# A block's one-hot on the vector engine: one broadcast comparison, or four comparisons with a scalar per partition

## The chip, the cores and the metric

The kernel runs on one core of one Trainium2 chip. The core has a matrix engine (PE, with its weight loads shown as PEld), a vector engine (DVE), a scalar engine (ACT), a general engine (POOL), and a queue engine (SP). Each works through its own program in order, and they meet at semaphores. The metric is the device time of one execution in microseconds (us), the median over the runs.

## What is computed

A graph layer, a four-layer linear-attention mixer and a slice-attention block over 6250 nodes of 256 features. The change lies in the graph layer. For every edge the layer weighs the features of its `dst` node by an exponential and adds them up per `src` node:

```python
def _L0_gnn_ref(x, idx, elem, Ws, bs, aw, ab):
    feats = jnp.einsum('nd,hdo->hno', x, Ws) + bs[:, None, :]
    ...
    src, dst = (idx[0], idx[1])
    score = a_s[:, src] + a_d[:, dst] + aw_e[:, None] * elem[None, :] + ab[:, None]
    w = jnp.exp(-jax.nn.relu(score / 20.0))
    dst_f = feats[:, dst]
    seg = lambda vals: jax.ops.segment_sum(vals, src, num_segments=N)
    pooled = jax.vmap(lambda wi, fi: seg(wi[:, None] * fi))(w, dst_f)
    row_sum = jax.vmap(lambda wi: seg(wi))(w)
    out = pooled / row_sum[:, :, None]
```

There are 100000 edges. The mixer (layer norms, linear attention, feed-forward with 1024 inner features, four layers) takes most of the matrix work.

## The kernel before

The nodes are worked on in 50 tiles of R = 125 rows, in 13 groups of up to four tiles. The mixer's layers run over the groups. In the first part of the program the edges are sorted by the tile of their `src` node, by vector and general engine beside the first layer, and written to DRAM as records. In the middle part the records are read in 220 blocks (NB) of 512 slots, as TE = 4 columns of 128 slots; each half of a block (two columns) belongs to one tile of nodes.

A list `order`, made once when the program is built, names the stages (`up`, `down`, `attend`, `keys`, `edge`, `edge_half` and so on), and every engine walks the same list and does its own part of each stage. Items `edge k` and `edge_half k` are put between the mixer's stages at equal distances of planned matrix time. Since a block's work is spread over several items, block j is dealt with like this:

- POOL gathers the block's 512 feature rows from the table in DRAM by four indirect DMAs, one for each column (L804), three items ahead.
- DVE makes the transposed one-hot of the block in `edge_half j` (`one_hot_T`, L1249), which PE needs for the scores in `edge j+2` (L1848).
- DVE sums PE's scores (L1491), adds the gathered part (L1255), ACT takes relu and exponential, and DVE multiplies the gathered features by the weights (`weigh`, L1239) in `edge j+3`.
- DVE makes the one-hot of the block in `edge_half j+3` (`one_hot`, L1243): for each slot (partition) and column, 125 values that are 1 where the slot's row number within its tile is the position, else 0. The buffers are `oh_ring`, NO = 2 of them, and the semaphore is `oh_set`.
- PE takes that one-hot as weights and the weighed features as moving data in `edge j+5` (L1859, in two halves, each of two products), and DVE adds the two sums to the accumulator (`acc`, L1503).

Around the change the order on DVE in a pair of items is thus: L1491, two L1503, L1255, L1239, two loads of tile numbers into registers (L1511), L1249, L1243, then whatever the mixer has there. On PE the score products of item k (L1848) wait until DVE has done the first L1503 of item k-1, because both use the same bank:

```python
if k > 2:
    e.wait_ge(e_done[0], k - 2)
```

`row` holds the row number of every slot, 880 columns, written once before the blocks; `iota_row` holds 0 to 124 in every partition, made at the start. Both lie in the core's buffer memory and start at partition 0.

Of the kernel before, what the change touches and what calls it, by code (L numbers as in the profile page):

```python
# [6 lines left out]
ALU, ACT, AX = mybir.AluOpType, mybir.ActivationFunctionType, mybir.AxisListType  # L7
P = 128


def build_program(nc, x, src, dst, edge_weight, Ws, bs, aw, ab, Wq, Wk, Wv, Wo, bo, ln1_g, ln1_b, W1, b1, W2, b2,
# [13 lines left out]
    R = 125  # L25
# [18 lines left out]
    TE = 4  # L44
# [270 lines left out]
    with ctx:  # L315
# [6 lines left out]
        iota_row = sb("iota_row", [P, R])  # L322
# [32 lines left out]
        NG, NO, NR = 6, 2, 6  # L355
# [25 lines left out]
        bc = lambda ap, shape: ap.to_broadcast(shape)  # L381
# [60 lines left out]
        node, row = arena[:, 0:SLOTS], arena[:, SLOTS:2 * SLOTS]  # L442
# [3 lines left out]
        oh_ring = [arena[:, ga + i * TE * R:ga + (i + 1) * TE * R] for i in range(NO)]  # L446
# [90 lines left out]
        oh_set, ohT_set, sc_set, p_set = sem("oh_set"), sem("ohT_set"), sem("sc_set"), sem("p_set")  # L537
# [525 lines left out]
        def _(e):  # L1063
# [8 lines left out]
            def full(n):  # L1072

                e.wait_ge(v_full, n + 1)
                return bank_v[n % NV]
# [164 lines left out]
                    .then_inc(p_set, 1)  # L1240

            def one_hot(j):
                e.tensor_tensor(oh_ring[j % NO].rearrange("p (t r) -> p t r", t=TE),  # L1243
                                bc(iota_row[:, :].unsqueeze(1), [P, TE, R]),
                                bc(row[:, TE * j:TE * j + TE].unsqueeze(2), [P, TE, R]), ALU.is_equal).then_inc(oh_set, 1)

            def one_hot_T(j):
                e.wait_ge(*rows_in(j))
# [27 lines left out]
            for i in range(P // DH):  # L1276
                o = e.memset(bd32[i * DH:(i + 1) * DH, i * DH:(i + 1) * DH], 1.0)
# [23 lines left out]
            for item in order:  # L1301
                stage, *at = item
                n = v_at[item]
                if stage == "slice_setup":
                    q, = at
                    b = full(n)
                    for i in range(2):
# [6 lines left out]
                        o = e.tensor_scalar(to, to, rtemp[0:3, h:h + 1], None, ALU.mult)  # L1314
# [23 lines left out]
                elif stage == "keys" and at[2] == KC - 1:  # L1338
# [3 lines left out]
                    for c in range(KC):  # L1342
                        e.wait_ge(a_full, na + c + 1)
                        o = e.tensor_reduce(mg[:, c:c + 1], bank_a[(na + c) % NA][:, 0:cols_of(s)], AX.X, ALU.max)  # L1344
# [9 lines left out]
                elif stage == "queries":  # L1354
                    l, s, i = at
# [24 lines left out]
                elif stage == "context" and at[2] == KC - 1:  # L1380
# [11 lines left out]
                    else:  # L1392
                        for c in range(KC):
                            o = e.scalar_tensor_tensor(kh[:, c * D:(c + 1) * D], kh[:, c * D:(c + 1) * D],
                                                       kstate["al"][:, c:c + 1], b[:, c * D:(c + 1) * D], ALU.mult,
                                                       ALU.add)
                        o.then_inc(v_done, 1)
                elif stage == "finish":
# [4 lines left out]
                    for c in range(KC):  # L1403
                        o = e.tensor_scalar(kh[:, c * D:(c + 1) * D], kh[:, c * D:(c + 1) * D], rs[:, c:c + 1], None,
                                            ALU.mult)
                    o.then_inc(kh_set, 1)
                    b = full(n)
                    for c in range(KC):
                        o = e.tensor_tensor(ctxT[:, c * P:(c + 1) * P], b[:, c * P:(c + 1) * P], bd32[:, :], ALU.mult)
                    o.then_inc(v_done, 1)  # L1410
                elif stage == "attend":
                    l, s, i = at
# [25 lines left out]
                elif stage == "down" and at[2] % 2 and at[3]:  # L1438
                    l, s, i, _ = at
# [11 lines left out]
                elif stage == "edges":  # L1451
# [9 lines left out]
                    for k in range(3):  # L1461
                        o = e.tensor_copy(a3[:, :, k, :], av)
# [9 lines left out]
                elif stage == "rows":  # L1472
                    e.wait_ge(a_done, a_end("rows"))
                    for k in range(3):
                        for to, of in zip(by_chunks(ew_parts[k]), by_chunks(ewT)):
                            o = e.tensor_copy(to, of)
                        if k < 2:
                            step(o)
                            for to, of in zip(by_chunks(ew_parts[k]), by_chunks(ewT)):
                                o = e.tensor_tensor(of, of, to, ALU.subtract)  # L1480
                            step(o)
                    o.then_inc(ew_set, 1)
                elif stage == "edge":
# [6 lines left out]
                    if 2 <= k <= NB + 1:  # L1490
                        o = e.tensor_reduce(sc_of(k).rearrange("p (t h) -> p t h", h=HG),  # L1491
                                            ps_as.rearrange("p (t k h) -> p t h k", t=TE, k=3), AX.X, ALU.add)
# [20 lines left out]
                elif stage == "edge_half":  # L1513
# [6 lines left out]
                    if k >= 3:  # L1520
                        one_hot(k - 3)
# [50 lines left out]
                elif stage == "tokens":  # L1572
# [11 lines left out]
                    for q, i, rows in halves:  # L1584
                        t = e.tensor_scalar(half(part(tok, q), i), bfx[rows, (2 * q + i) * 64:(2 * q + i + 1) * 64],
                                            norm[rows, q:q + 1], None, ALU.mult)
                    step(t)
                    for q, i, rows in halves:
                        b, o = full(n + q), half(part(tok, q), i)
                        t = e.scalar_tensor_tensor(o, half(b, i), rn[rows, q:q + 1], o, ALU.mult, ALU.add)  # L1590
# [4 lines left out]
                    for i in range(2):  # L1595
                        rows = slice(i * 64, (i + 1) * 64)
                        t = e.tensor_copy(lv[rows], bv[rows, :, i * 64:(i + 1) * 64])
# [7 lines left out]
                    for i in range(2):  # L1605
                        rows = slice(i * 64, (i + 1) * 64)
                        t = e.tensor_tensor(pv[rows, :, i * 64:(i + 1) * 64], lv[rows],
                                            bc(lst[rows].unsqueeze(2), [64, PAIRS, G]), ALU.mult)
# [386 lines left out]
```

## Time and profile before

| | |
|---|---|
| median of 3 runs | 3390.44 us |
| the runs | 3378.61 to 3392.93 us |
| span of the profiled execution | 3482.0 us |
| the page's own time beside the span | none given; the profile shows the span alone |
| PE busy in the span | 3221.5 us (93%) |
| DVE busy | 2347.5 us (67%) |
| POOL busy | 2056.9 us (59%) |
| L1243 (the one-hot) | 220 instructions, 147.2 us |

The profiled execution is longer than the runs (3482.0 against 3390.44 us), so durations come from it and are set against its span; the runs give the level. Busy times overlap between engines, so a share of busy time is no share of the end time. Some records of matrix products are missing from the trace, which shows as waits for "remote" or "another core or an unknown queue" on this single core. In the rows below a line such as "L1243 DVE TENSOR_TENSOR arena<-iota_row,arena 128x500 f32 x220 | 147.2, 669" is: source line, engine, operation, what is written from what, shape, count, busy us in all, mean ns of one.

### The profile page before, as it was taken

The numbers are of one execution on the slowest core, as the hardware profiler recorded it, in microseconds if no ns is written. First come the engines' busy times: TensorE is split into PE (matmuls) and PEld (weight loads), VectorE is DVE, ScalarE is ACT, GpSimd is POOL, SyncE is SP. The second block draws the span as 40 slices with busy tenths as digits, with TensorE's granted clock in tenths as the row PEclk, the third lists the DMA queues.
The fourth block names the chain that finished last, engine by engine and source line by source line (L and its number), as shares of the span: only waits on it lengthen the run. The fifth ranks groups of instructions, "written<-read, shape, count | busy, mean of one in ns | idle before, by whom it ended". The sixth has DMA issues, their size and how long they took to land.

```text
span 3482.0 us, 43961 instructions
## 1 busy us (share of the span) xinstructions
PE 3221.5 (93%) x13869; PEld 2325.5 (67%) x13869; DVE 2347.5 (67%) x6155; ACT 1184.5 (34%) x2126; POOL 2056.9 (59%) x1776
## 2 busy tenths in 40 slices
PE   8888999999899999999889899898999998999989
PEld 6665667777677777767566666576666666665668
DVE  7998888854454555545677777676666666769951
ACT  3443333333233333323333334243342424422320
POOL 3330577777777777777377677773777777711100
PEclk9999999999999999999999999899999999999999
DMA  3422122222322222322355454454455555422125
GB/s 115 144 96 78 37 50 44 49 49 43 81 47 47 49 50 44 76 55 58 101 136 141 130 138 136 125 141 138 134 152 143 147 147 146 132 82 71 69 101 174
DMA packets 226182, 339.26 MB, mean 97 GB/s; under 512 B 51501, under 2 KB 179755, under 8 KB 225702
## 3 DMA queue, kind: packets, MB, share of 16 engines
q0 software_dynamic: 67840, 119.33, 16.2%
q1 hardware_dynamic: 119502, 162.08, 14.4%
q10 hardware_dynamic: 38616, 55.04, 5.0%
q8 instruction: 118, 1.93, 0.2%
q14 instruction: 106, 0.87, 0.1%
HBM read 248.16 MB, written 87.29 MB: 96 GB/s over the span
## 4 chain that ended last, share of the span: by engine, by line
PE 63%; DVE 21%; issue 5%; another core or an unknown queue 5%; POOL 2%; ACT 2%; DMA 1%; DVEq 1%; ACTq 0%; SPq 0%
PE bank_v L1817 16%; PE bank_a L1804 16%; PE bank_e L1859 8%; PE bank_v L1749 4%; PE bank_a L1721 3%; PE bank_v L1792 3%; PE bank_a L1643 3%; PE bank_v L1709 3%; PE bank_v L1967 2%; POOL arena L804 2%; DVE acc L1503 1%; DVE st L1080 1%; DVEq L1511 1%; DVE arena L1243 1%
## 5 line engine op out<-in xcount | busy, mean ns | idle before, releaser
L804 POOL DMA_INDIRECT arena<-gather_table,arena x880 | 954.7, 1085 | 456.2 <-issue 247.4
L846 POOL DMA_INDIRECT edge_records<-acc x800 | 969.3, 1212 | 402.9 <-issue 402.9
L1817 PE MATMUL bank_v<-W_sb,gT 128*125 128x256 f32 x3200 | 747.1, 385 | 18.3 <-issue 13.7
L1804 PE MATMUL bank_a<-hT,W_sb 128*128 128x500 f32 (+1 forms) x1664 | 716.1, 578 | 13.8 <-issue 12.3
L1817 PEld LDWEIGHTS bank_v<-W_sb,gT 128*125 128x125 f32 x3200 | 602.7, 191 | 122.0 <-issue 26.1
L1804 PEld LDWEIGHTS bank_a<-hT,W_sb 128*128 128x128 f32 x1664 | 317.4, 194 | 326.2 <-issue 307.2
L1859 PE MATMUL bank_e<-arena 128*125 128x260 f32 x1760 | 467.9, 410 | 5.6 <-issue 3.1
L881 ACT ACTIVATE gT<-bank_a,cols 128x500 f32<-128x500 f32 (+1 forms) x416 | 274.2, 661 | 466.1 <-PE bank_a L1804 375.1
L1859 PEld LDWEIGHTS bank_e<-arena 128*125 128x125 f32 x1760 | 327.5, 197 | 57.8 <-issue 7.7
L881 ACT ACTIVATE hT<-bank_a,cols 128x500 f32<-128x500 f32 (+1 forms) x208 | 145.6, 747 | 491.5 <-PE bank_a L1643 378.2
L1239 DVE TENSOR_TENSOR arena<-arena 128x1024 f32<-128x1024 f32 x220 | 268.3, 1220 | 0.0
L1441 DVE TENSOR_TENSOR xs<-bank_v,xs 125x512 f32<-125x512 f32 x100 | 68.9, 689 | 264.6 <-PE bank_v L1817 201.8
L1503 DVE TENSOR_TENSOR acc<-acc,bank_e 125x260 f32 x440 | 184.9, 420 | 91.1 <-PE bank_e L1859 31.8
L1025 ACT ACTIVATE esc<-esc 128x16 f32<-128x16 f32 x220 | 46.9, 213 | 486.8 <-DVE esc L1255 262.6
L1344 DVE TENSOR_REDUCE kst<-bank_a 128x1 f32<-128x500 f32 (+1 forms) x104 | 66.3, 655 | 200.5 <-PE bank_a L1721 191.3
L1749 PE MATMUL bank_v<-h,ek 125*128 125x256 f32 x800 | 184.8, 383 | 3.3 <-ACT ek L881 2.3
L1721 PE MATMUL bank_a<-hT,Wqkv 128*128 128x500 f32 (+1 forms) x416 | 180.8, 575 | 5.3 <-ACT hT L881 4.2
L1709 PE MATMUL bank_v<-Wqkv,hT 128*125 128x256 f32 x800 | 182.7, 380 | 0.2 <-issue 0.2
L1709 PEld LDWEIGHTS bank_v<-Wqkv,hT 128*125 128x125 f32 x800 | 150.7, 189 | 38.9 <-issue 18.3
L856 POOL TENSOR_TENSOR acc<-acc,b_rows 125x1024 f32<-125x1024 f32 (+1 forms) x13 | 29.5, 2272 | 237.4 <-DVE h L1107 123.0
L1749 PEld LDWEIGHTS bank_v<-h,ek 125*128 125x128 f32 x800 | 151.4, 191 | 26.2 <-DVE gT L1364 3.8
L881 ACT ACT_TABLE_LOAD x126 | 161.7, 1283 | 15.3 <-issue 10.2
(292 smaller groups left out, 4366.1 us busy)
## 6 DMA issues: line engine op xcount, KB each, us to landing
residual<-xs SPq DMA_DIRECT2D x60, 500.0 KB
xs<-residual SPq DMA_DIRECT2D x58, 500.0 KB
arena<-edge_rows ACTq DMA_DIRECT2D x220, 125.0 KB
queries<-qT_out SPq DMA_DIRECT2D x48, 500.0 KB
qT_in<-queries ACTq DMA_DIRECT2D x39, 500.0 KB
arena<-gather_table,arena POOLq DMA_INDIRECT x880
edge_records<-acc POOLq DMA_INDIRECT x800
slice_weights<-arena SPq DMA_DIRECT2D x12, 1000.0 KB, 5.0
```

Source lines behind the costliest of these rows:

```text
L804: e.indirect_dma_start(g_of(j)[:, i, :], None, table_d, bass.IndirectOffsetOnAxis(ap=node[:, TE * j + i:TE * j + i + 1].bitcast(I32), axis ...
L846: e.indirect_dma_start(rec_d, bass.IndirectOffsetOnAxis(ap=pos_i[:, f:f + 1], axis=0), r3[:, f, :], None).then_inc(d_rec, 16)
L881: e.activation(to, of, func, **k).then_inc(a_done, 1)
L1239: e.tensor_tensor(gf, gf, bc(g[:, :, HG * DG:ROW].unsqueeze(3), [P, TE, HG, DG]), ALU.mult)\
L1503: e.tensor_tensor(to, to, ps_sum[h], ALU.add).then_inc(e_done[h], 1)
L1643: o = e.transpose(b[:, i * R:(i + 1) * R], X[:, i, c * P:(c + 1) * P], ident[0:R, 0:R])
L1709: o = e.matmul(b[0:R, i % 2 * D:(i % 2 + 1) * D], hv[:, k, i * R:(i + 1) * R], W[:, k, 0:D], start=k == 0, stop=k == KC - 1)
L1721: o = e.matmul(b[:, 0:n], W[:, k, D + c * P:D + (c + 1) * P], hv[:, k, 0:n], start=k == 0, stop=k == KC - 1)
L1749: o = e.matmul(b[:, c * D:(c + 1) * D], ek[:, a:a + P], h1[:, i * D:(i + 1) * D], start=i == 0, stop=i == tiles(s) - 1)
L1804: o = e.matmul(b[:, 0:n], W[:, k, f * P:(f + 1) * P], hv[:, k, 0:n], start=k == 0, stop=k == KC - 1)
L1817: o = e.matmul(b[0:R, i % 2 * D:(i % 2 + 1) * D], gv[:, f, i * R:(i + 1) * R], W2_sb[:, f * D:(f + 1) * D], start=f == 0, stop=f == FB - 1)
L1859: o = e.matmul(ps_sum[h], oh_ring[j % NO][:, i * R:(i + 1) * R], g_of(j)[:, i, :], start=i == TH * h, stop=i == TH * (h + 1) - 1)
```

## The change

The one comparison of two inputs that are both broadcast (`iota_row` along the columns, `row` along the 125 positions) becomes four comparisons, one for each column, each of `iota_row` with one number per partition as scalar. The values written are the same, in the same places. Only the last of the four reports to `oh_set`.

```diff
             def one_hot(j):
-                e.tensor_tensor(oh_ring[j % NO].rearrange("p (t r) -> p t r", t=TE),
-                                bc(iota_row[:, :].unsqueeze(1), [P, TE, R]),
-                                bc(row[:, TE * j:TE * j + TE].unsqueeze(2), [P, TE, R]), ALU.is_equal).then_inc(oh_set, 1)
+                for i in range(TE):
+                    o = e.tensor_scalar(oh_ring[j % NO][:, i * R:(i + 1) * R], iota_row[:, :],
+                                        row[:, TE * j + i:TE * j + i + 1], None, ALU.is_equal)
+                o.then_inc(oh_set, 1)
```

DVE's program in the middle of the blocks, before, where one item's one-hot is followed at once by the next item (`esc` are scores, `arena` holds gathered rows and one-hots):

```order
L1239 TENSOR_TENSOR arena<-arena 128x4x256
L1511 TENSOR_LOAD tids
L1511 ISA x2
L1511 TENSOR_LOAD tids
L1511 ISA x2
L1249 TENSOR_SCALAR arena<-arena,iota_part 125x512
L1243 TENSOR_TENSOR arena<-iota_row,arena 128x500
L1491 TENSOR_REDUCE esc<-bank_e 128x16
L1503 ISA
L1503 TENSOR_TENSOR acc<-acc,bank_e 125x260
```

The same place after the change, where every line number behind L1242 is one higher:

```order
L1239 TENSOR_TENSOR arena<-arena 128x4x256
L1512 TENSOR_LOAD tids
L1512 ISA x2
L1512 TENSOR_LOAD tids
L1512 ISA x2
L1250 TENSOR_SCALAR arena<-arena,iota_part 125x512
L1244 TENSOR_SCALAR arena<-iota_row,arena 128x125 x4
L1492 TENSOR_REDUCE esc<-bank_e 128x16
L1504 ISA
L1504 TENSOR_TENSOR acc<-acc,bank_e 125x260
```

Nothing else moves on DVE, and the programs of the other engines keep their instructions and their order.

## Rows read from the trace of the kernel before

**Rows 1.** The page: the span, and busy time, share and instructions by engine

```profile
span 3482.0 us, 43961 instructions
...
PE 3221.5 (93%) x13869; PEld 2325.5 (67%) x13869; DVE 2347.5 (67%) x6155; ACT 1184.5 (34%) x2126; POOL 2056.9 (59%) x1776
```

**Rows 2.** Busy time by engine in the stretch of the blocks

```profile
core 0: us, PE busy (x) PEld busy (x) DVE busy (x) ACT busy (x) POOL busy (x), PEclk, DMA share, GB/s
1712.00:3066.00 1354.00, 1216.89 (x5466) 882.01 (x5467) 958.09 (x2407) 511.73 (x932) 930.73 (x856) 0.95 0.49 136
```

**Rows 3.** The chain of work from 1700 to 3070 us, by line

```profile
by line: PE bank_e L1859 20.0%; PE bank_v L1817 12.3%; another core or an unknown queue 11.9%; PE bank_a L1804 11.4%; issue 8.5%; POOL arena L804 5.7%; DVE acc L1503 3.3%; DVEq L1511 2.7%; PE bank_v L1792 2.5%; DVE arena L1243 2.2%; PE bank
```

**Rows 4.** Who waited for whom, 1712 to 3066 us: in total, times, longest

```profile
DVE esc L1491 <- remote: 120.4, 41, 8.0
...
PE bank_e L1848 <- DVE acc L1503: 47.2, 24, 10.9
...
DVE esc L1255 <- DMA arena<-gather_table,arena: 3.2, 3, 1.5
```

**Rows 5.** Groups of DVE's instructions, 1712 to 3066 us

```profile
L1239 DVE TENSOR_TENSOR arena<-arena 128x1024 f32<-128x1024 f32 x220 | 268.3, 1220 | 0.0
...
L1243 DVE TENSOR_TENSOR arena<-iota_row,arena 128x500 f32<-128x500 f32 x220 | 147.2, 669 | 0.8 <-issue 0.8
L1249 DVE TENSOR_SCALAR arena<-arena,iota_part 125x512 bf16<-125x512 bf16 x219 | 81.3, 371 | 20.1 <-issue 18.2 <-DVE st L1103 0.3
```

**Rows 6.** DVE in order of time, one block: start, us, what

```profile
2005.14 1.22 DVE L1239 TENSOR_TENSOR arena<-arena 128x1024 f32<-128x1024 f32 x1
2006.27 0.35 DVE L1249 TENSOR_SCALAR arena<-arena,iota_part 125x512 bf16<-125x512 bf16 x1
2006.54 0.67 DVE L1243 TENSOR_TENSOR arena<-iota_row,arena 128x500 f32<-128x500 f32 x1
```

**Rows 7.** DVE in order of time, another block, with four scalar operations in a row

```profile
2046.06 0.66 DVE L1243 TENSOR_TENSOR arena<-iota_row,arena 128x500 f32<-128x500 f32 x1
2046.65 1.37 DVE L1107 TENSOR_SCALAR h<-xs,st 125x256 f32<-125x256 f32 x4
2047.94 0.19 DVE L1491 TENSOR_REDUCE esc<-bank_e 128x16 f32<-128x48 f32 x1
```

**Rows 8.** DVE in order of time: operations with one scalar per partition, elsewhere

```profile
32.48 0.24 DVE L1314 TENSOR_SCALAR acc<-acc 3x64 f32<-3x64 f32 x1
32.65 0.46 DVE L1311 TENSOR_SCALAR arena<-bank_v,acc 128x64 f32<-128x64 f32 x2
...
302.76 0.62 DVE L1404 TENSOR_SCALAR kh<-kh,kst 128x256 f32<-128x256 f32 x2
...
3364.98 2.11 DVE L1585 TENSOR_SCALAR gT<-W_sb,Wqkv 64x64 f32<-64x64 f32 x8
```

**Rows 9.** Single lines: duration in ns, minimum/median/maximum

```profile
L1404 DVE TENSOR_SCALAR kh<-kh,kst x8: 340/351/406, 302.8 to 2388.9; 128x256 f32<-128x256 f32 x8
...
L1249 DVE TENSOR_SCALAR arena<-arena,iota_part x220: 337/349/590, 1711.6 to 3050.0; 125x512 bf16<-125x512 bf16 x110
```

**Rows 10.** POOL's gathers: durations of one, and the group, 1712 to 3066 us

```profile
L804 POOL DMA_INDIRECT arena<-gather_table,arena x880: 940/946/2004, 1666.1 to 3055.7; - x176
...
L804 POOL DMA_INDIRECT arena<-gather_table,arena x856 | 930.7, 1087 | 417.0 <-issue 240.7 <-PE bank_e L1859 89.5 <-remote 86.8
```

**Rows 11.** Gathers and DVE's operations beside them in order of time

```profile
2950.91 1.27 POOL L804 DMA_INDIRECT arena<-gather_table,arena  x1 [0.30 <-issue]
2951.71 0.58 DVE L1249 TENSOR_SCALAR arena<-arena,iota_part 125x512 bf16<-125x512 bf16 x1 [0.35 <-issue]
2952.22 0.66 DVE L1243 TENSOR_TENSOR arena<-iota_row,arena 128x500 f32<-128x500 f32 x1
2952.49 1.21 POOL L804 DMA_INDIRECT arena<-gather_table,arena  x1 [0.30 <-issue]
```

## The prediction

> **What bounds the kernel now.** I read the page first. In its list of engines the reader is to see that PE is busy for 93% of the span and DVE for 67% [rows 1]: PE is the engine to beat, and an operation on DVE costs time only where PE, or the chain, waits for it. The change touches DVE in the stretch of the blocks alone, so the next view was that of busy time by stretch. From 1712 to 3066 us, 1354 us for 220 blocks, or 6.15 us a block, PE is busy 1217 us, DVE 958 us (71%) and POOL 931 us [rows 2]. DVE has some 1.8 us a block in which it does nothing, so it does not bound the stretch as a whole. It may still bound pieces of it.
>
> That is read from the chain of waits of this stretch. Products of PE lead it, but L1243, the one-hot, stands on it with 2.2% [rows 3]. The chain runs over 1370 us, so that is 30.1 us. One L1243 holds DVE for 0.59 us, from its own start to the start of what follows it (2046.65 - 2046.06, [rows 7]), so about 51 of the 220 one-hots lie on the chain. The other 169 lie in time that something else fills. The waits by pair say the same from PE's side: PE stood 24 times, 47.2 us in all, at the score products (L1848) because DVE's accumulation of the item before (L1503) came late, while DVE in its turn stood 41 times, 120.4 us in all, for PE (a record of PE is missing there, so the releaser is called remote) [rows 4]. Who waits changes from place to place.
>
> **What is taken away.** 220 comparisons of 128x500, 669 ns each by their own length [rows 5]. On the engine the next operation starts before the last one has drained, so what counts is the distance of starts, 0.59 us.
>
> **What is added.** 880 comparisons of 128x125 with one scalar per partition. None of that size is in the trace, but neighbours are. L1404 (128x256, one such scalar, buffer memory to buffer memory) takes 0.62 us for two, of which the last is 0.351 us long, so the starts are 0.27 us apart [rows 8, 9]. L1314 (3x64, also one scalar) starts 0.17 us ahead of what follows it [rows 8]. The 192 columns between them cost 0.10 us, 0.52 ns a column. Operations with two tensor inputs go at half that pace: L1239's 1024 columns take 1.13 us from start to start [rows 6] and L1243's 500 take 0.59, so 524 columns cost 0.54 us, 1.03 ns a column, with a start-up of 0.59 - 0.515 = 0.075 us. On the line of L1314 and L1404, 125 columns cost 0.17 + 61 x 0.00052 = 0.20 us, of which 0.135 us is start-up. Four in a row with their scalars do not hide each other's start-up: L1107, with two scalars and 256 columns, takes 1.29 us for four, 0.32 us each [rows 7]. So four comparisons hold DVE for 0.80 us in place of 0.59 us: **+0.21 us a block**. The half of the columns' time that is saved, 0.26 us, is worth less than four longer start-ups in place of one, 0.47 us.
>
> Here a page speaks the other way, and it is set apart. The Trainium skill, "VectorE: DVE Perf Modes", section on the fixed extra latency of operations that read SBUF, gives 58 cycles plus columns divided by the mode's factor at 0.96 GHz; an estimate by it is (58 + 63)/0.96 = 126 ns for one comparison, 0.50 us for four, 0.09 us a block less than now. The rows of L1404 and L1107 above do not agree with it: they show 0.20 and 0.32 us where columns at that pace and 58 cycles would give 0.13 and 0.19.
>
> Bounds of one comparison. Below: L1243's own start-up, 0.075 us, as if the scalar cost nothing, and 125 columns at 0.52 ns: 0.14 us, 0.56 us for four. Above: 125 is odd, and no operation with one source and an odd count is in the trace; at 1.03 ns a column it is 0.135 + 0.129 = 0.265 us, 1.06 us for four. L1585 gives the same upper end from another side: eight operations of 64 columns, whose outputs lie in alternating halves of the partitions, 2.11 us, about 0.265 us each [rows 8]. I take 0.20 us, since both neighbours with all partitions in one range lie on that line.
>
> **What it meets on POOL.** The row of L1249, the one operation of this kind that every block already has, shows a mean of 371 ns [rows 5] with a median of 349 and a longest of 590 [rows 9]. The longest ones stand while a gather runs: at 2951.71 L1249 takes 0.58 us beside a gather that ends at 2952.18 [rows 11]. So an operation with a scalar per partition loses 22 ns on the average to POOL, and four lose **0.09 us a block**; below, nothing; above, one collision of the longest kind in every block, 0.24 us. The two-input comparison is hardly held up itself, it holds up POOL: the gather begun at 2952.49, while L1243 runs, takes 1.21 us [rows 11], where the median is 0.95 [rows 10]. Gathers have a mean of 1087 and a median of 946 ns [rows 10], 121 us over 856 of them, which I put down to DVE's long two-input operations, mostly L1239 and L1243. By their busy times (268.3 and 147.2 us, [rows 5]) about a third of it, 40 us, is L1243's, and goes. But DVE stood for a gather only 3 times, 3.2 us in all [rows 4], and POOL has 5.7% of the chain [rows 3]; 5.7% of 40 us is **-2.3 us**.
>
> **What is not moved.** No semaphore is added and `oh_set` is reported by the last comparison. PE uses the one-hot in `edge j+5`, at least one item, 6 us, after it is made, and that covers 0.3 us; without that cover PE would wait at L1859. Queued behind the comparisons on DVE are L1491 and L1503 of the next item or the mixer's norms, and those are what PE waits for.
>
> **The sum.** 51 x (0.21 + 0.09) = 15.3 us on the chain, less 2.3 us: +13.0 us against the profiled span of 3482 us, 0.37%. Put on the median of the runs (3390.4 us; the profile is 2.7% above it, and I take the microseconds over as they are): 3403.4, say **3404 us**.
>
> **The rivals.**
>
> 1. *No faster pace, or each comparison waits for the one ahead.* 4 x 0.265 = 1.06 us, +0.47 with +0.09 us of collisions: 51 x 0.56 - 2.3 = +26 us, **3417 us**. For it: the odd count, and L1585. Against: L1404 and L1314 differ from L1585 in nothing but the partitions.
> 2. *DVE becomes the bound in more places.* The chain takes in a one-hot only where there is no slack at all; a DVE that is late by 0.3 us a block, 66 us over the stretch, makes PE wait at places that have slack now. With 100 of 220 blocks it is 100 x 0.30 - 2.3 = +28 us, **3418 us**; with all of them +64 us, 3454 us. For it: the 24 waits of PE at L1848. Against: 1.8 us a block of idle time, and the 41 times in which DVE waits for PE.
> 3. *The delay is swallowed.* The chain's steps on "another core or an unknown queue" (11.9%) are missing records; where PE really was busy, the one-hot ahead of it was not on the chain. With 20 blocks: +6 - 2.3 us, **3394 us**.
> 4. *Faster, by the gathers.* The 40 us that POOL waits for L1243 would be worth their whole only if POOL bound the stretch: 15 - 40 = -25 us, **3365 us**. It decides once 15 + 17 = 32 of the 40 us lie on the chain, four fifths. Against: the 3.2 us for which DVE waits for a gather.
> 5. *The scalar costs nothing.* 0.56 us for four: (-0.03 + 0.09) x 51 - 2.3 = +1 us, **3391 us**. Against: L1107's four in a row.
> 6. *The gathers lose.* Each comparison may shut POOL out for its whole length, as L1243 does now for 0.66 us; four of some 0.28 us (0.20 us of starts and the 0.08 us by which L1404's 0.351 exceeds its 0.27) are 1.12 us, and 40 us would become 40 x 1.12/0.66 = 68. On the chain's share that is +1.6 in place of -2.3 us, 3407 us; if POOL, which is taken up for 931 + 241 us of 1354 [rows 2, 10], becomes the bound, all 28 us count: 15 + 28 = +43 us, **3434 us**. For it: POOL's narrow room. Against: where L1249 and a gather meet at 2951.71, it is L1249 that is held up [rows 11].
>
> Beside the sixth stands a rule: the Trainium skill, "SBUF — State Buffer", section on SBUF's two sides, says that a two-port operation of DVE locks POOL out of SBUF for its whole length, so that descriptors of POOL's DMAs are not written. The trace shows the lock on both engines, 590 ns for an L1249 and 2004 ns for a gather at the longest [rows 9, 10], but not which of them a short comparison would hold up.
>
> **How the numbers follow.** This kernel's measurement tells about 0.5% (17 us) from no change. My forecast, 3397 to 3410 us, has a chance of 0.47; the rivals have 0.12, 0.17, 0.12, 0.04, 0.03 and 0.05 in their order. The forecast lies below the mark of 3407 us in four fifths of its range. So faster by over 0.5% is the fourth rival, 0.04; within 0.5% is 0.38 + 0.12 + 0.03 = 0.53; slower is 0.09 + 0.12 + 0.17 + 0.05 = 0.43. The range that leaves out no more than 2 in 10 runs from a little under the fifth rival's 3391, for the scatter of the runs, to the second rival at 140 blocks (+40 us): 3386 to 3430 us.
>
> **What would show it.** In the changed kernel 880 comparisons of 128x125, some 0.28 us long each with starts 0.20 us apart, some of them 0.1 to 0.25 us longer beside a gather; DVE's busy time in the stretch up by about 0.3 x 220 = 66 us; the mean gather down from 1087 towards 1040 ns; the one-hot on the chain with more than 51 x 0.8 us; PE's waits at L1848 for L1503 longer than 47 us. Starts 0.26 us apart would be the first rival. The prediction is wrong if the stretch of the blocks does not grow by 5 to 20 us though DVE's share does, or if the time moves before 1712 or after 3066 us, where nothing is changed.

## The result and the profile after

The change makes the kernel slightly faster: 3375.1 us, the median of 12 runs (3369.6 to 3385.3), against 3389.0 us before (12 runs, 3375.9 to 3392.9). The medians differ by 13.9 us and the means by 10.9 us. The ratio on record is 0.9974 with a 95% interval of 0.9963 to 0.9985, a gain of 5 to 13 us, and that gain is used below. It is inside the half per cent that the prediction called no change, but the time lies below its range of 3386 to 3430 us.

The profiled execution of the kernel before had been 3482.0 us long [rows 1], 93 us above its runs. So that like is compared with like, the kernel before was profiled once more; this execution took 3388.2 us with a span of 3386.4 us. It is called "profiled again" below.

> The kernel before once more, unchanged, for a profile whose span lies near the median of the runs (the one shown before the prediction spans 3482.0 us, 93 us above the median). Theory G (the gathers): in this profile VectorE waits for gathers much oftener than 3 times and POOL's gathers hold a far larger share of the chain than 5.7% between 1700 and 3070 us; the mean gather is about 1087 ns against 1069 ns in the changed kernel, and the stretch from the first gather to the last is about 14 us longer than the changed kernel's 1273 us. Theory D (VectorE's time alone, or something outside the block stretch): the waits for gathers stay near 3 us in all, and the 14 us lie elsewhere.

The profile after, on its page (it answers to [rows 1]; L1243 has become L1244, and lines behind it are one higher):

```profile
span 3369.6 us, 44621 instructions
...
PE 3169.5 (94%) x13869; PEld 2303.3 (68%) x13869; DVE 2394.1 (71%) x6815; ACT 1183.3 (35%) x2126; POOL 2045.6 (61%) x1776
```

Busy time of the stretch of the blocks, first in the changed kernel, then in the kernel before, profiled again (columns as in [rows 2]):

```profile
1712.00:3000.00 1288.00, 1206.44 (x5640) 894.84 (x5639) 1028.00 (x3141) 519.60 (x950) 916.97 (x856) 0.98 0.53 146
```

```profile
1712.00:3000.00 1288.00, 1198.37 (x5592) 886.39 (x5591) 971.42 (x2431) 518.30 (x944) 934.77 (x856) 0.98 0.52 145
```

VectorE is busy 57 us longer over the stretch and POOL 18 us less for the same 856 gathers. The granted clock is 0.98 of the upper level of 2.4 GHz in both, so it explains nothing here. In [rows 2] it was 0.95.

DVE's groups by line in the changed kernel (they answer to [rows 5]), and the duration of L1244's single instructions in ns, minimum/median/maximum (as in [rows 9]):

```profile
L1239 DVE TENSOR_TENSOR arena<-arena 128x1024 f32<-128x1024 f32 x220 | 268.4, 1220 | 0.0
...
L1244 DVE TENSOR_SCALAR arena<-iota_row,arena 128x125 f32<-128x125 f32 x880 | 193.4, 295 | 1.7 <-issue 1.7
```

```profile
L1244 DVE TENSOR_SCALAR arena<-iota_row,arena x880: 264/278/503, 1725.4 to 2954.8; 128x125 f32<-128x125 f32 x176
```

The chain of work over the same stretch (as in [rows 3]): the kernel before, profiled again, from 1700 to 2975 us, then the changed one from 1700 to 2960 us:

```profile
by line: POOL arena L804 40.2%; issue 13.4%; PE bank_e L1859 10.7%; PE bank_v L1817 6.4%; DMA arena<-gather_table,arena 5.8%; PE bank_a L1804 5.5%; PE bank_v L1792 1.5%; DVEq L1511 1.4%; DVE st L1080 1.2%; DVE arena L1243 1.2%; DVE acc L150
```

```profile
by line: POOL arena L804 28.5%; PE bank_e L1860 13.8%; issue 11.4%; PE bank_v L1818 8.7%; PE bank_a L1805 7.1%; DMA arena<-gather_table,arena 2.7%; DVE arena L1244 2.5%; DVEq L1512 2.3%; DVE acc L1504 2.2%; PE bank_v L1750 1.7%; DVE st L108
```

This is the view that overturns the argument. In an execution of ordinary length POOL's gathers lead the chain with 40.2%; [rows 3] gave them 5.7%. After the change they still lead, with 28.5%, and the one-hot has risen from 1.2 to 2.5%.

Who waited for whom from 1712 us to the ends of these stretches (as in [rows 4]; in total, times, longest), before (profiled again), then after:

```profile
DVE esc L1255 <- DMA arena<-gather_table,arena: 143.1, 75, 6.8
...
PE bank_e L1848 <- DVE acc L1503: 56.4, 37, 5.4
DVE esc L1491 <- PE bank_e L1859: 47.0, 48, 2.3
```

```profile
DVE esc L1256 <- DMA arena<-gather_table,arena: 83.9, 53, 6.9
...
PE bank_e L1849 <- DVE acc L1504: 50.5, 38, 4.3
DVE esc L1492 <- PE bank_e L1860: 40.6, 50, 3.1
```

VectorE stood 75 times, 143.1 us in all, for a gather to land, where [rows 4] shows 3 times and 3.2 us. The change takes 59 us from this wait. It did not bring the longer wait of PE for VectorE that was forecast: 50.5 us after, 56.4 before.

The gathers themselves, before (profiled again) and after (as in [rows 10]):

```profile
L804 POOL DMA_INDIRECT arena<-gather_table,arena x880 | 959.0, 1090 | 337.6 <-issue 262.9 <-PE bank_e L1859 61.1 <-DVE arena L1471 9.9
```

```profile
L804 POOL DMA_INDIRECT arena<-gather_table,arena x880 | 940.7, 1069 | 347.9 <-issue 262.0 <-PE bank_e L1860 64.6 <-DVE arena L1472 14.3
```

POOL has hardly any room here. From the start of the first gather to the end of the last it is 1286.6 us in the kernel before; gathers take 959.0 us of them and the pauses between gathers ("issue") 262.9 us, together 95%. In [rows 10] the two had been 930.7 and 240.7 us of a stretch of 1354 us, 87%. The 1286.6 us became 1274.3 us with the change, 12.3 us less. The two profiled executions differ by 16.8 us; 5.4 us of that lie ahead of the first gather, where nothing was changed, and can't be the change's doing.

Unhindered, 880 gathers of the median 946 ns would take 832.5 us. What lies above that is called the *hold* below: 959.0 - 832.5 = 126.5 us before, 940.7 - 832.5 = 108.2 us after, 18.3 us less. The trace also says beside which line a hold falls: I took each gather that has an operation of VectorE running 0.13 us after its start, and added up what it took above 946 ns. Before, 70 gathers beside L1243 make 18.6 us of hold and 207 beside L1239 make 98.2. After, 82 beside L1244 make 3.1 us and 206 beside L1239 make 90.4.

How a hold looks is seen best where the same gather meets the operation at the same place. In the kernel before:

```profile
1774.61 0.66 DVE L1243 TENSOR_TENSOR arena<-iota_row,arena 128x500 f32<-128x500 f32 x1
1774.88 1.21 POOL L804 DMA_INDIRECT arena<-gather_table,arena  x1 [0.31 <-issue]
```

In the changed kernel (one row for the four comparisons):

```profile
1784.93 0.85 DVE L1244 TENSOR_SCALAR arena<-iota_row,arena 128x125 f32<-128x125 f32 x4
1785.19 1.01 POOL L804 DMA_INDIRECT arena<-gather_table,arena  x1 [0.30 <-issue]
```

The first gather ends 0.82 us after the comparison does (1776.09 against 1775.27), as if it had begun its main part only then. The second meets a piece of 0.28 us and loses 0.06 us.

### The profile page after: what moved, and what is told of

Read it like the earlier page. It is cut to its first block, busy times and chain, and to the rows that moved or that the text cites. A ratio compares the mean times of both kernels' runs of the same rounds, so it can differ in the third digit from the quotient of the medians.

```text
span 3369.6 us, 44621 instructions
## 1 busy us (share of the span) xinstructions
PE 3169.5 (94%) x13869; PEld 2303.3 (68%) x13869; DVE 2394.1 (71%) x6815; ACT 1183.3 (35%) x2126; POOL 2045.6 (61%) x1776
## 4 chain that ended last, share of the span: by engine, by line
PE 57%; DVE 22%; POOL 11%; issue 6%; DMA 2%; ACT 1%; DVEq 1%; SPq 0%; ACTq 0%
PE bank_v L1818 15%; PE bank_a L1805 14%; POOL arena L804 11%; PE bank_e L1860 5%; PE bank_v L1750 4%; PE bank_a L1722 3%; PE bank_v L1710 3%; PE bank_a L1644 3%; PE bank_v L1793 3%; PE bank_v L1968 3%; DVE st L1080 1%; DMA arena<-gather_table,arena 1%; DVE h L1107 1%; DVE arena L1244 1%; DVE qst L1374 1%
## 5 line engine op out<-in xcount | busy, mean ns | idle before, releaser
L804 POOL DMA_INDIRECT arena<-gather_table,arena x880 | 940.7, 1069 | 347.9 <-issue 262.0
L1818 PE MATMUL bank_v<-W_sb,gT 128*125 128x256 f32 x3200 | 731.8, 381 | 5.3 <-ACT gT L881 3.6
L1818 PEld LDWEIGHTS bank_v<-W_sb,gT 128*125 128x125 f32 x3200 | 596.2, 189 | 98.2 <-ACT gT L881 6.9
L1860 PE MATMUL bank_e<-arena 128*125 128x260 f32 x1760 | 450.3, 400 | 0.0
L1860 PEld LDWEIGHTS bank_e<-arena 128*125 128x125 f32 x1760 | 319.3, 191 | 45.8 <-issue 1.4
L1239 DVE TENSOR_TENSOR arena<-arena 128x1024 f32<-128x1024 f32 x220 | 268.4, 1220 | 0.0
L1244 DVE TENSOR_SCALAR arena<-iota_row,arena 128x125 f32<-128x125 f32 x880 | 193.4, 295 | 1.7 <-issue 1.7
```

Of the source, the lines that this page charges most:

```text
L804: e.indirect_dma_start(g_of(j)[:, i, :], None, table_d, bass.IndirectOffsetOnAxis(ap=node[:, TE * j + i:TE * j + i + 1].bitcast(I32), axis ...
L1239: e.tensor_tensor(gf, gf, bc(g[:, :, HG * DG:ROW].unsqueeze(3), [P, TE, HG, DG]), ALU.mult)\
L1244: o = e.tensor_scalar(oh_ring[j % NO][:, i * R:(i + 1) * R], iota_row[:, :], row[:, TE * j + i:TE * j + i + 1], None, ALU.is_equal)
L1818: o = e.matmul(b[0:R, i % 2 * D:(i % 2 + 1) * D], gv[:, f, i * R:(i + 1) * R], W2_sb[:, f * D:(f + 1) * D], start=f == 0, stop=f == FB - 1)
L1860: o = e.matmul(ps_sum[h], oh_ring[j % NO][:, i * R:(i + 1) * R], g_of(j)[:, i, :], start=i == TH * h, stop=i == TH * (h + 1) - 1)
```

## The experiments

Two theories. **G**: POOL's gathers set the pace in much of the stretch of the blocks. An operation of VectorE with two inputs in SBUF, the core's buffer memory, holds a gather that begins beside it until it ends; the four short comparisons hold it less, and that is worth more than VectorE's extra 0.2 us a block. **D**: the gathers matter little; what helps is that short operations fit VectorE's queue better, or something else about its time. Each run below was timed against the kernel before on the same chip.

**The second input taken away, the length kept.** The kernel before, with

```diff
-e.tensor_tensor(oh_ring[j % NO]..., bc(iota_row...), bc(row...), ALU.is_equal).then_inc(oh_set, 1)
+e.tensor_reduce(oh_ring[j % NO]..., bc(ident[:, 0:R].unsqueeze(1), [P, TE, R]).unsqueeze(3), AX.X, ALU.max).then_inc(oh_set, 1)
```

> The kernel before with its one comparison replaced by one operation of the same 128 x 500 elements that has a single SBUF input: a maximum over an axis of length one of the identity matrix's first 125 columns, repeated four times. It costs VectorE about the same 0.59 us per block, but computes no comparison, so the aggregate is not the reference's. It takes the second input away and leaves the instruction count, VectorE's time and the rest as they were. Theory G: the 19 us of hold at this line go to nearly nothing and no price is paid on VectorE, so it is faster than the kernel before by 12 to 22 us, more than the change itself. Theory D (shorter operations help by themselves): the same time as before, within 4 us.

Measured: 3355.3 us, ratio 0.9910 (0.9893 to 0.9927), 30 us faster (25 to 36). The groups of POOL and of DVE by line in this kernel:

```profile
L804 POOL DMA_INDIRECT arena<-gather_table,arena x880 | 929.2, 1056 | 337.0 <-issue 260.8 <-PE bank_e L1858 62.5 <-DVE arena L1470 9.9
```

```profile
L1243 DVE TENSOR_REDUCE arena<-ident 128x500 f32<-128x500 f32 x220 | 145.8, 663 | 1.5 <-issue 1.5
```

The operation is as long as before (663 against 669 ns) and there are as many. Beside it 71 gathers lose 0.2 us together instead of 18.6. The whole hold falls from 126.5 to 929.2 - 832.5 = 96.7 us, by 29.8 us, and the time by 30 us. One pair in its timeline:

```profile
1771.01 0.65 DVE L1243 TENSOR_REDUCE arena<-ident 128x500 f32<-128x500 f32 x1
1771.28 0.95 POOL L804 DMA_INDIRECT arena<-gather_table,arena  x1 [0.30 <-issue]
```

The gather begins at the same 0.27 us into the operation as at 1774.88 above, and takes 0.95 us in place of 1.21. This run also turns a comparison into a maximum, so the name of the operation could be the cause. A pair from the kernel before, profiled again, speaks against that. Here an operation has two inputs and the same name as the comparison, but one input (`bank_v`) lies in PE's result banks and not in SBUF:

```profile
2510.32 0.69 DVE L1441 TENSOR_TENSOR xs<-bank_v,xs 125x512 f32<-125x512 f32 x1
2510.62 0.95 POOL L804 DMA_INDIRECT arena<-gather_table,arena  x1 [0.30 <-issue]
```

The 16 gathers beside L1441, and 137 beside L1503 (0.42 us, one input in `bank_e`), lose nothing on the average in that execution. The 12 beside L1437 (1.22 us, both inputs in SBUF) lose 521 ns each. So it is the second input from SBUF that holds a gather.

Theory D, which gave no change, falls. Theory G's 12 to 22 us was too little: the hold beside L1239 fell as well, from 98.2 to 86.1 us, which was not foreseen and may be chance of how gathers and blocks fall together.

**Four comparisons, but with two inputs.** The changed kernel, with

```diff
-    o = e.tensor_scalar(oh_ring[...], iota_row[:, :], row[:, TE * j + i:TE * j + i + 1], None, ALU.is_equal)
+    o = e.tensor_tensor(oh_ring[...], iota_row[:, :], bc(row[:, TE * j + i:TE * j + i + 1], [P, R]), ALU.is_equal)
```

> The change with its four comparisons as operations of two SBUF inputs each (the row number broadcast along the 125 columns) in place of a scalar per partition: as many instructions as in the changed kernel, each about 0.2 us. Theory G (a gather that begins beside an operation of two SBUF inputs waits for its end): the relief is lost in part, the gathers beside this line are held again, and the time comes back to 3382 to 3400 us, slower than the changed kernel by 7 us or more. Theory D (four shorter operations suit VectorE's queue better than one long one, whatever their inputs): the time stays at the changed kernel's 3375 us, within 4 us.

Measured: 3378.5 us, ratio 0.9983 (0.9970 to 0.9996), about 3 us above the changed kernel with overlapping intervals. Theory G's number failed, and theory D's came true. Its two groups:

```profile
L804 POOL DMA_INDIRECT arena<-gather_table,arena x880 | 945.6, 1075 | 355.8 <-issue 262.4 <-PE bank_e L1860 67.6 <-DVE arena L1472 18.8
```

```profile
L1244 DVE TENSOR_TENSOR arena<-iota_row,arena 128x125 f32<-128x125 f32 x880 | 192.7, 281 | 1.1 <-issue 1.1
```

The hold is 113.1 us, of which 82 gathers beside L1244 have 5.8 us, 71 ns each (3.1 us, 38 ns each, with the scalar). So in the changed kernel it is not the scalar operand that frees the gathers. It is that the operation is cut: a gather gets in at the end of a piece, and a piece is 0.28 us long. With this correction theory G fits both runs; theory D fits this one but not the one before it.

**The old comparison, or a filler of one input, on top.** Both add one operation ahead of the four of the changed kernel; the results of either are read by nobody. They also differ in what they write, 500 columns against 4.

```diff
+e.tensor_tensor(pad..., bc(iota_row...), bc(row...), ALU.is_equal)                              # two inputs
+e.tensor_reduce(pad[:, 0:TE], bc(iota_row[:, :].unsqueeze(1), [P, TE, R]), AX.X, ALU.max)       # or: one input
```

> The changed kernel with the old comparison of two SBUF inputs added ahead of the four new ones, written to a scratch that nobody reads: VectorE has 0.59 us per block more to do (130 us over the 220 blocks), and the gathers meet the two-input operation as before. Theory G: slower than the kernel with the one-source filler by some 10 to 25 us, with some 70 gathers held beside the added line. Theory D: the two kernels take the same time, within 4 us, both slower than the changed kernel by 30 to 130 us.

> The changed kernel with a filler of one SBUF input added ahead of the four comparisons: a maximum over the same broadcast 500 columns, to a scratch that nobody reads, about 0.59 us per block, so the same time on VectorE as the added two-input comparison. Theory G: the gathers beside it keep their 946 ns, and the kernel is faster than the one with the two-input filler by 10 to 25 us. Theory D: the same time as with the two-input filler, within 4 us.

Measured: 3400.5 us (ratio 1.0046, 1.0031 to 1.0062) with two inputs and 3398.3 us (1.0043, 1.0027 to 1.0059) with one. They don't differ, where theory G said 10 to 25 us and theory D no difference: theory D's number came true. The waits of the first of them, then of the second, for a gather to land, and POOL's groups:

```profile
DVE esc L1260 <- DMA arena<-gather_table,arena: 33.8, 16, 4.6
```

```profile
DVE esc L1258 <- DMA arena<-gather_table,arena: 29.4, 19, 4.6
```

```profile
L805 POOL DMA_INDIRECT arena<-gather_table,arena x880 | 938.8, 1067 | 371.4 <-issue 255.7 <-PE bank_e L1864 102.2 <-DVE arena L1476 9.8
```

```profile
L805 POOL DMA_INDIRECT arena<-gather_table,arena x880 | 928.2, 1055 | 383.2 <-issue 254.5 <-PE bank_e L1862 114.9 <-DVE arena L1474 9.9
```

The hold does differ, by 10.6 us (938.8 against 928.2 us of gathers; in the first kernel 18.7 us of hold lie beside the added comparison). But VectorE hardly waits for gathers any more, 30 us against 83.9, and POOL waits 12.7 us longer for PE's buffers in the kernel with less hold (114.9 against 102.2): what it gains it loses again as a wait. With 0.59 us more per block VectorE is late itself, and POOL's hold is covered. This reading came after the result, so the pair is no support for theory G. It does price VectorE: 220 x 0.59 = 130 us of added work cost 23 us by the ratios (1.0043 against 0.9974), 18% of it.

**The price on VectorE alone.** Both kernels with only two of a block's four columns gathered after the first blocks:

```diff
-for i in range(TE):
+for i in range(TE if j < NG else TE // 2):
     e.indirect_dma_start(g_of(j)...
```

> The kernel before with only two of a block's four columns gathered from block NG on; the other two columns keep what an earlier block left there, so the aggregate is not the reference's. POOL has half its gathers to do in the block stretch and can't set the pace. Both theories: faster than the kernel before. It serves as the base of the next run.

> The changed kernel with the same halving of the gathers (two of four columns, stale data in the others). Theory G: with POOL out of the way only the price on VectorE is left, 0.21 us per block, and this kernel is slower than the kernel before with halved gathers by 5 to 15 us (my prediction's own term without the gathers was 15). Theory D (the four short operations help by themselves): faster than it by about 9 us, as with all the gathers.

Measured: 3305.4 us with the one comparison and 3322.3 us with the four. The change now costs 17 us, a little above theory G's 5 to 15 (ratios to the kernel before 0.9769, 0.9756 to 0.9782, and 0.9823, 0.9809 to 0.9836). POOL's group in the first of the two shows that POOL stood for PE instead of the other way:

```profile
L804 POOL DMA_INDIRECT arena<-gather_table,arena x452 | 488.2, 1080 | 722.8 <-PE bank_e L1859 632.4 <-issue 73.6 <-DVE arena L1471 9.9
```

It was idle 632 us for buffers that PE had not yet freed, where it had been 61 us. With half the gathers POOL sets no pace; only the added work on VectorE is left, and its price is near the 15 us that the prediction gave it.

**The larger hold.** If cutting an operation frees the gathers, L1239, with five times the hold, is the better place. The changed kernel, with its weighing cut into two or four:

```diff
-e.tensor_tensor(gf, gf, bc(g[:, :, HG * DG:ROW].unsqueeze(3), [P, TE, HG, DG]), ALU.mult).then_inc(p_set, 1)
+for i in range(0, TE, n):       # n = 2 or 1
+    o = e.tensor_tensor(gf[:, i:i + n], gf[:, i:i + n], bc(g[:, i:i + n, HG * DG:ROW].unsqueeze(3), [P, n, HG, DG]), ALU.mult)
+o.then_inc(p_set, 1)
```

> The changed kernel with the weighing of a block (line 1239, one operation of two SBUF inputs, 1.22 us) cut into two of two columns each, about 0.62 us. In the changed kernel 206 gathers begin beside that operation and are 90 us longer in sum than the unhindered 946 ns. Theory G (POOL's gathers set the pace of the block stretch, and an operation of two SBUF inputs holds a gather till its end, so that a shorter one holds it less): the hold falls to about 45 us, POOL gains 45 us, VectorE loses 0.06 us per block (13 us of its time), and the kernel is faster than the changed one by 15 to 35 us. Theory D (VectorE's time sets the pace): slower by 2 to 10 us.

> The changed kernel with the weighing cut into four operations of one column each, about 0.32 us. Theory G: the hold at this line falls from 90 us to about 25, VectorE gains some 0.2 us per block to do (about 45 us, of which the filler's run says that about a fifth shows), and the kernel is faster than the changed one by 20 to 50 us. Theory D: slower by about 9 us. Against the cut in two it decides whether the hold or the instruction count weighs more.

Measured: 3347.4 us in two (ratio 0.9899, 0.9883 to 0.9915) and 3344.5 us in four (0.9892, 0.9874 to 0.9909). By the ratios to the kernel before this is 25 and 28 us faster than the changed kernel (0.9974). POOL's group in two, then in four:

```profile
L804 POOL DMA_INDIRECT arena<-gather_table,arena x880 | 897.9, 1020 | 371.7 <-issue 259.3 <-PE bank_e L1862 86.5 <-DVE arena L1474 18.8
```

```profile
L804 POOL DMA_INDIRECT arena<-gather_table,arena x880 | 878.3, 998 | 371.6 <-issue 254.4 <-PE bank_e L1862 103.7 <-DVE arena L1474 9.9
```

The hold goes from 108.2 to 65.4 and 45.8 us; the part beside the weighing from 90.4 to 47.4 and 22.6. The cut in four takes 20 us more hold than the cut in two and gives only 2 to 3 us more time, less than the intervals can show. Its DVE group shows the price:

```profile
L1240 DVE TENSOR_TENSOR arena<-arena 128x256 f32<-128x256 f32 x880 | 314.1, 418 | 0.0
```

This is 314.1 us of VectorE in place of 268.4, and VectorE's wait for gathers is down to 27.1 us: there is little left to win from POOL.

**The weighing cut, the one comparison kept.** Is the change still worth its price then? The same cuts on the kernel before, and a middle way, the weighing in four with two comparisons of two columns each:

```diff
+for i in range(0, TE, 2):
+    o = e.tensor_tensor(oh_ring[j % NO][:, i * R:(i + 2) * R]..., bc(iota_row...[P, 2, R]), bc(row[:, TE * j + i:TE * j + i + 2]...), ALU.is_equal)
```

> The kernel before, its one comparison kept, with the weighing cut into two operations of two columns each. The cut took 48 us of hold and 28 us of time from the changed kernel. Theory G, with both prices on the table (the one-hot's 0.21 us per block on VectorE costs 17 us where POOL has slack, its hold of 19 us on POOL counts where POOL sets the pace): the two cuts add up less than singly, so this kernel lands within 6 us of the changed kernel with the same cut, 3341 to 3355 us. Were the gain of the change independent of POOL's load, it would lie 9 us above that kernel, at 3356 us or more.

> The kernel before, its one comparison kept, with the weighing cut into four operations of one column each. With POOL relieved further, the change's price on VectorE should outweigh its relief. Theory G: equal to the changed kernel with the same cut or faster, 3333 to 3347 us. A gain independent of POOL's load would put it 9 us above, at 3353 us.

> A middle way as candidate: the weighing in four, and the one-hot as two comparisons of two SBUF inputs and 250 columns each, which costs VectorE about 0.06 us per block instead of 0.21 and holds a gather for half as long as the single comparison. Theory G: the fastest of the three, 3332 to 3345 us; it would be refuted as the best if it lies above the single comparison with the same cut by more than 4 us.

Measured: with the weighing in two, 3352.6 us (0.9910, 0.9894 to 0.9927) against the changed kernel's 0.9899; in four, 3344.3 us (0.9883, 0.9866 to 0.9899) against 0.9892; the middle way 3345.4 us (0.9887, 0.9870 to 0.9903). Within their intervals the change is worth nothing beside either cut; the estimates go from 9 us faster with the weighing whole, over 4 us faster and 3 us slower, to 17 us slower with half the gathers, in the order in which POOL is relieved. The middle way, expected to be the fastest, is no better than the single comparison. The three kernels with the weighing in four beat the changed kernel by about 30 us and the kernel before by 37 to 40, and the simplest of them needs no change of the one-hot.

## Why the prediction was wrong

The failed step is the last term of the sum, the relief of the gathers: "5.7% of 40 us is -2.3 us". That the two-input comparison holds gathers, and that the change takes this hold away, was right. What the relief is worth was wrong.

- *The share on the chain.* It was taken from [rows 3] and the 3.2 us of [rows 4], out of an execution 93 us longer than the runs, with a lower granted clock in the blocks (0.95 against 0.98) and with 11.9% of the chain put down to missing records. Why that execution was longer, no run shows. An execution of ordinary length has POOL's gathers at 40.2% of the chain and 143.1 us of waits for them. The prediction noted that the profile was 2.7% too long, took its microseconds over, and did not doubt its shares.
- *A share of the chain as the factor.* Even 40.2% is too little. With the one-input operation, where VectorE has nothing more to do, 29.8 us less hold gave 30 us (25 to 36) less time, so the whole counted. That fits a POOL that is taken up for 95% of the stretch, and it is an argument from that figure; the run itself shows the size alone.
- *The hold beside L1243.* 40 us was a third of the whole by busy time. Counted by gather it is 18.6 us, because a hold grows with the length of what is met: 266 ns a gather beside L1243, 475 beside L1239. This error made the relief too large, so it does not explain why the kernel became faster. The mean gather went to 1069 ns, not to 1040.

The share alone would not have turned the forecast: 40.2% of 18.6 us is 7.5 us, and 15.3 - 7.5 still says slower. With the whole of the 18.3 us that went, it is 15.3 - 18.3 = -3 us. The rest of the gain is VectorE's term, below.

The other steps:

- *Starts 0.20 us apart, 0.28 us long, four in 0.80 us*: right. Starts are 0.195 us apart (the median over 660 steps), the length is 278 ns, and four hold VectorE for 0.80 us to the start of what follows, the median over the 220 blocks (0.78 in the 166 where VectorE goes straight on). The first and fifth rivals fall with it. The estimate by the Trainium skill, "VectorE: DVE Perf Modes", section on the fixed extra latency of operations that read SBUF, was 126 ns; the trace does not agree.
- *Collisions of 0.09 us a block*: nearly right. 127 of the 880 comparisons are over 330 ns, together 14.7 us above 278, or 0.07 us a block. VectorE's busy time rose by 57 us, not 66.
- *51 of 220 one-hots on the chain, +15.3 us*: too large in the real kernel, and its agreement with the 17 us at half the gathers is luck in part. The 51 comes from [rows 3] too. In the execution of ordinary length L1243 has 1.2% of 1275 us, 15.3 us or 26 one-hots; an estimate from it is 26 x 0.30 = 7.8 us, and 7.8 - 18.3 = -10.5 us, inside the measured gain. If the whole of the hold counts, a gain of 5 to 13 us leaves 5 to 13 us for this term. That POOL's lateness covers the rest is argued from this difference; no run prices it in the real kernel. The second and third rivals, other sizes of this term, are not needed.
- *PE's wait at L1848 above 47 us and a longer stretch*: wrong. The wait is 50.5 us, but 56.4 us before in the execution that compares, and the last accumulation begins at 2961.2 us in place of 2976.7.
- *The fourth rival, faster by the gathers, 3365 us at 0.04*: this is what happened, with 18 us of hold in place of 40. Its condition was that four fifths of the relief count, and what was held against it, the 3.2 us, was the row that misled.
- *The sixth rival, that four short operations hold longer than one*: refuted by the 3.1 us beside L1244. The rule set beside it, from the Trainium skill, "SBUF — State Buffer", section "SBUF: two separate sides", is that the shared ports are locked for an operation's whole length, by two SBUF inputs too when the other side reads SBUF. The runs agree: a gather ends 0.82 us after the two-input operation, and loses nothing beside a one-input one of the same length. In the changed kernel the operation is cut, and with it the time for which a gather is held.

What stays open: why the hold beside L1239 also moved (98.2 us before, 90.4 after, 86.1 with one input). Each is one execution, and no run separates chance from cause. So the 30 us of the one-input kernel can't be split into the part of its own line and the part of L1239's.

## What to carry to other kernels

Before a share of the chain or a wait is used as a factor, compare the profile's span with the runs; where they differ by more than the effect that is sought, take another profile, because here the durations of single operations agreed between the two executions and the shares did not. Where POOL issues indirect transfers all the time, count what its instructions take above their median beside each of VectorE's two-input operations, and cut the longest of those first: here two pieces of L1239 gave 25 us in the changed kernel and 30 us in the kernel before, for 15 us of VectorE's time, the one-hot's four pieces 5 to 13 us. Such a cut trades one engine's time for another's, so it pays only until the relieved engine is no longer waited for.

## What was not expected of the hardware

An operation with two SBUF inputs delays a gather until it ends, and a held gather ends 0.82 us after it: 0.818 us in the median beside the weighing and 0.819 beside the comparison (the kernel before, profiled again). A maximum of one SBUF input over the same 500 columns, 663 ns long, delayed 71 gathers by 3 ns each on the average.

Between two such operations, back to back, a gather mostly gets through: the longest hold beside the weighing was 1059 ns whole (in the kernel before, profiled again), 528 ns in two pieces and 306 ns in four. It does not always. In the run `before_weigh4` three gathers were held over a second operation too, and in `weigh4_tt2` ten:

```profile
2716.18 2.69 POOL L804 DMA_INDIRECT arena<-gather_table,arena  x1 [0.30 <-issue]
2716.24 0.67 DVE L1245 TENSOR_TENSOR arena<-iota_row,arena 128x500 f32<-128x500 f32 x1
2716.83 1.22 DVE L1439 TENSOR_TENSOR xs<-xs,b_rows 125x1024 f32<-125x1024 f32 x1
```

This gather of `before_weigh4` ends 0.82 us after the second operation (2718.87 against 2718.05). What decides whether it gets through, no run shows.
